# Coupling products written across partition halves, in the first feed-forward of a fused two-layer kernel

**Trace summary.** How to read it: one execution, slowest core, us unless ns; L and a number is a source line. 1 busy time by engine, 2 the same in 40 slices (tenths; PEclk the granted TensorE clock), 3 DMA queues, 4 the chain that set the end, 5 groups by cost and what they waited for, 6 DMA issues and landing times.

```text
span 375.0 us, 5747 instructions
## 1 busy us (share of the span) xinstructions
PE 345.5 (92%) x2019; PEld 245.0 (65%) x2019; DVE 291.2 (78%) x637; ACT 230.7 (62%) x323; POOL 66.6 (18%) x108
## 2 busy tenths in 40 slices
PE   0899999999998786997979999999999999999996
PEld 0576868778783221594437777777777778885655
DVE  3759787677754499775699999899989998639763
ACT  1354434334307655656597888888888888655461
POOL 3470010010001000047022300403242214001000
PEclk9999999999999999999998999999999999999999
DMA  6500000000000000000000000000000000000101
GB/s 186 146 3 2 0 3 1 2 0 2 0 2 0 1 0 0 2 1 2 0 0 2 1 0 2 0 0 0 0 0 0 0 0 2 0 3 0 30 28 56
DMA packets 10100, 4.43 MB, mean 12 GB/s; under 512 B 4056, under 2 KB 9952, under 8 KB 10080
## 3 DMA queue, kind: packets, MB, share of 16 engines
q1 hardware_dynamic: 9360, 4.10, 4.0%
q10 hardware_dynamic: 720, 0.07, 0.1%
HBM read 3.12 MB, written 1.05 MB: 11 GB/s over the span
## 4 chain that ended last, share of the span: by engine, by line
PE 78%; DVE 11%; ACT 7%; issue 2%; DMA 1%; POOL 0%; DVEq 0%
PE b L1505 15%; PE sc L1487 13%; PE b L1298 8%; PE turn L1496 7%; PE sc L1273 7%; PE sc L1546 3%; PE turn L1563 2%; PE b L1563 2%; DVE nrm L801 2%; PE turn L1285 2%; PE b L1285 2%; DVE band L983 1%; PE turn L1246 1%; PE b L1546 1%; DVE st L788 1%
## 5 line engine op out<-in xcount | busy, mean ns | idle before, releaser
L1505 PE MATMUL b<-v,pT 128*128 128x128 f32 x512 | 63.4, 278 | 0.0
L1505 PEld LDWEIGHTS b<-v,pT 128*128 128x128 f32 x512 | 60.8, 195 | 0.6 <-issue 0.5
L1046 DVE TENSOR_SCALAR band<-scores 128x2048 uint8<-128x2048 f32 (+1 forms) x51 | 57.0, 1172 | 1.3 <-ACT scores L650 1.3
L1487 PE MATMUL sc<-ybuf,qbuf 128*128 128x512 f32 x120 | 54.0, 592 | 0.0
L650 ACT ACTIVATE scores<-sc 128x1024 f32<-128x1024 f32 x32 | 32.6, 1024 | 18.9 <-PE sc L1487 15.9
L1496 PEld LDWEIGHTS turn<-ident,probs 128*128 128x128 f32 x256 | 30.0, 144 | 11.9 <-issue 7.4
L1298 PE MATMUL b<-v,pT 128*128 128x128 f32 x272 | 36.3, 280 | 1.0 <-DVE pT L897 0.9
L1496 PE MATMUL turn<-ident,probs 128*128 128x128 f32 x256 | 34.1, 277 | 3.2 <-ACT pT L704 1.6
L1487 PEld LDWEIGHTS sc<-ybuf,qbuf 128*128 128x128 f32 x120 | 21.8, 190 | 22.5 <-issue 22.5
L1098 DVE CUSTOM_DVE_ANT_0 probs<-mult,scores 128x2048 f32<-128x2048 uint8 x16 | 36.4, 2274 | 0.0
L704 ACT ACTIVATE pT<-turn 128x1024 f32<-128x1024 f32 x32 | 32.7, 1022 | 6.0 <-PE turn L1496 6.0
(11 more groups left out here) (268 smaller groups left out, 601.3 us busy)
## 6 DMA issues: line engine op xcount, KB each, us to landing
xres<-in_L_attn_x SPq DMA_DIRECT2D x4, 256.0 KB, 7.4
out<-xres SPq DMA_DIRECT2D x4, 256.0 KB, 2.3
wmod<-in_L_wmod SPq DMA_DIRECT2D x2, 192.0 KB, 5.3
wmod<-in_L_wmod SPq DMA_DIRECT2D x1, 384.0 KB, 7.5
wfc_raw<-in_L_ffn_w_fc SPq DMA_DIRECT2D x4, 64.0 KB
wpr_raw<-in_L_ffn_w_proj SPq DMA_DIRECT2D x1, 256.0 KB
wqkv<-in_L_attn_W_qkv SPq DMA_DIRECT2D x1, 192.0 KB, 4.4
wqkv_raw<-in_L_attn_Wq SPq DMA_DIRECT2D x1, 64.0 KB, 3.3
```

Source lines behind the costliest of these rows:

```text
L1046: last = nc.vector.tensor_scalar(steps8[:, k, a:b], scores[:, u, a:b], BAND_EDGES[k] / SCALE1, float(BAND_FLIPS[k]), ALU.is_ge, ALU.mult)
L1487: last = mm(bank[c], qbuf[:, u, :], kT[:, c * C:(c + 1) * C], start=True, stop=True)
L1505: last = mm(bank[6 + u][:, 0:P], pT[:, k // TPC, k % TPC, :], v[:, k, :], start=(k == 0), stop=(k == T - 1))
```

**Old kernel.**

| what | value |
| --- | --- |
| time, median of 3 runs | 380.05 us (376.93 to 380.06) |
| the profiled execution | 376.94 us, span 375.0 us |
| granted TensorE clock, mean | 0.995 of full speed |
| busy, share of the span | PE 92%, DVE 78%, ACT 62%, POOL 18% |
| the chain that ended last, by engine | PE 78%, DVE 11%, ACT 7%, issue 2% |

**Computes.**

```python
def _twist(x):
    o_r, o_i, p_r, p_i = jnp.split(x, 4, axis=-1)
    return jnp.concatenate([p_r, -p_i, -o_r, o_i], axis=-1)

gf = _global_net(x.mean(axis=1, keepdims=True), ...)      # sigmoid, one value
out = x
for _ in range(3):
    tf = _coupling_net(out, ...)      # 128 -> 128 -> 64 -> 32 -> 1; gelu, gelu, gelu, sigmoid
    combined = 0.7 * gf + 0.3 * tf
    coupling = 0.1 + adaptive_range * (combined - 0.5) * 2.0
    out = out + coupling * _twist(out)
```

**Modification.** The array vT and everything that made and kept it go. The product of coupling and twisted state is now taken from the state itself: two instructions for each chunk, each on 64 partitions, read one half of the partitions and write the other. The signs are in cpl_a and cpl_b, by a column turn_sign. For the chunks of r = 0 ScalarE makes the coupling right after each tanh; for r = 1 VectorE still does. TensorE gets two groups of three 128x128 products per cycle whose results nobody reads, and the order of the work ahead of the cycles changes. The diff, cut to its core:

```diff
@@ setup @@
-        twist = sb("twist", [P, P])
+        turn_sign = sb("turn_sign", [P, 1])
+        cpl_a2 = sb("cpl_a2", [P, 1])
...
-        vT = qT
-        loss = sign[:, 0, :, :].rearrange("p b t -> p (b t)").bitcast(F32).rearrange("p (r u t) -> p r u t", r=2, u=2)
+        scalars_ready = sem("scalars_ready")
@@ GpSimd: +1 on partitions 32..95, -1 on the others, in place of the twist matrix @@
-            pool.memset(twist[:, :], 0.0)
+            pool.memset(turn_sign[:, :], 1.0)
...
-            for j0, src, sgn in ((0, 64, 1.0), (32, 96, -1.0), (64, 0, -1.0), (96, 32, 1.0)):
-                pool.affine_select(out=twist[:, j0:j0 + 32], in_=twist[:, j0:j0 + 32],
-                                   compare_op=ALU.not_equal, fill=sgn, base=-src,
-                                   pattern=[[-1, 32]], channel_multiplier=1)
+            pool.affine_select(out=turn_sign[:, :], in_=turn_sign[:, :], compare_op=ALU.is_ge, fill=-1.0,
+                               base=-P // 4, pattern=[[0, 1]], channel_multiplier=1).then_inc(pool_chain, 1)
+            pool.wait_ge(pool_chain, 4 + G)
+            pool.affine_select(out=turn_sign[:, :], in_=turn_sign[:, :], compare_op=ALU.is_ge, fill=-1.0,
+                               base=3 * P // 4 - 1, pattern=[[0, 1]], channel_multiplier=-1)
@@ ScalarE @@
-            def fetch_twisted(k):
-                act.wait_ge(tw_psum, k + 1)
-                nc.scalar.activation(vT[:, k * C:(k + 1) * C], bank[TWIST_BANK[k]], ACT.Copy).then_inc(tw_ready, 1)
...
-            fetch_twisted(0)
-            fetch_twisted(1)
             gelu1(1, 0, 0)
             gelu1(1, 1, 0)
-            fetch_twisted(2)
             fetch_side(T + 3)
-            fetch_twisted(3)
+            gelu2(1, 0)
             gelu1(0, 0, 0)
-            gelu2(1, 0)
...
                 gelu3(0, cyc)
-                tanh_z(0, cyc)
+                for u in range(2):
+                    tanh_z0(u, cyc)
+                    act.wait_ge(y_ready[0], cyc * 2 + 2)
+                    act.wait_ge(th_ready[0], cyc * 2 + (u + 1))
+                    nc.scalar.activation(cpl[:, 0, u, :], th[:, 0, u, :], ACT.Identity, bias=cpl_a[:, :],
+                                         scale=cpl_b[:, :]).then_inc(cpl_ready, 1)
+
+            act.wait_ge(scalars_ready, 1)
...
-            for u in range(2):
-                act.wait_ge(th_ready[0], 2 * (CYCLES - 1) + (u + 1))
-                nc.scalar.activation(th[:, 0, u, :], th[:, 0, u, :], ACT.Identity, bias=cpl_a[:, :],
-                                     scale=cpl_b[:, :]).then_inc(cpl_ready, 1)
@@ VectorE: the factor and the offset of the coupling take the sign @@
-                nc.vector.tensor_scalar(cpl_b[:, :], arange[:, :], 0.3, None, ALU.mult)
+                dve.wait_ge(consts_ready, 1)
+                nc.vector.tensor_scalar(cpl_b[:, :], arange[:, :], turn_sign[:, :], 0.3, ALU.mult, ALU.mult)
...
-            link(nc.vector.tensor_scalar(cpl_a[:, :], cpl_a1[:, :], 0.1, None, ALU.add))
+            link(nc.vector.tensor_scalar(cpl_a2[:, :], cpl_a1[:, :], 0.1, None, ALU.add))
+            nc.vector.tensor_scalar(cpl_a[:, :], cpl_a2[:, :], turn_sign[:, :], None, ALU.mult).then_inc(scalars_ready, 1)
+            dve.wait_ge(scalars_ready, 1)
-            dve.wait_ge(tw_ready, G)
...
+            def turn_state(r, u, state_k):
+                for a, b in ((0, P // 2), (P // 2, P)):
+                    last = nc.vector.tensor_tensor(gain[a:b, r, u, :], cpl[P - b:P - a, r, u, :], state_k[P - b:P - a, :],
+                                                   ALU.mult)
+                return last
+
             def couple(r, cyc, at):
                 for u in range(2):
                     k = chunk_of(r, u)
-                    coupling(r, u, cyc)
-                    dve.wait_ge(dve_chain, at + (2 * u + 1))
-                    nc.vector.tensor_tensor(gain[:, r, u, :], cpl[:, r, u, :], vT[:, k * C:(k + 1) * C], ALU.mult)\
-                      .then_inc(dve_chain, 1)
-                    dve.wait_ge(dve_chain, at + (2 * u + 2))
+                    if r == 1:
+                        coupling(r, u, cyc)
+                        dve.wait_ge(dve_chain, at + (2 * u + 1))
+                    else:
+                        dve.wait_ge(cpl_ready, cyc * 2 + (u + 1))
+                    turn_state(r, u, state(cyc, k)).then_inc(dve_chain, 1)
+                    dve.wait_ge(dve_chain, at + ((2 * u + 2) if r == 1 else (u + 1)))
                     nc.vector.tensor_tensor(state(cyc + 1, k), state(cyc, k), gain[:, r, u, :], ALU.add)\
                       .then_inc(y_ready[r], 1)
 
-            def lose(r, cyc, at):
-                for u in range(2):
-                    ins = nc.vector.tensor_tensor(loss[:, r, u, :], cpl[:, r, u, :], state(cyc, chunk_of(r, u)),
-                                                  ALU.mult)
-                ins.then_inc(dve_chain, 1)
-                dve.wait_ge(dve_chain, at)
-                for u in range(2):
-                    k = chunk_of(r, u)
-                    vs = vT[:, k * C:(k + 1) * C]
-                    ins = nc.vector.tensor_tensor(vs, vs, loss[:, r, u, :], ALU.subtract)
-                ins.then_inc(dve_chain, 1)
...
-                couple(0, cyc, cyc * 12 + (base + 4))
-                lose(1, cyc, cyc * 12 + (base + 9))
-                lose(0, cyc, cyc * 12 + (base + 11))
+                couple(0, cyc, cyc * 6 + (base + 4))
...
-                nc.vector.tensor_tensor(gain[:, r, u, :], (cpl if g < 2 else th)[:, r, u, :],
-                                        vT[:, g * C:(g + 1) * C], ALU.mult).then_inc(gain_ready, 1)
+                turn_state(r, u, yT_last[:, g * C:(g + 1) * C]).then_inc(gain_ready, 1)
@@ TensorE @@
-            def twisted(k):
-                mm(bank[TWIST_BANK[k]], twist[:, :], yT[:, k * C:(k + 1) * C], start=True, stop=True)\
-                  .then_inc(tw_psum, 1)
...
-            pe.wait_ge(tw_ready, G - 1)
+            pe.wait_ge(wv1T_ready, 1)
+            layer1(1, 0, 0)
+            layer1(1, 1, 0)
+            pe.wait_ge(attn_added, T)
+            side_job(T + 3)
             layer2(1, 0)
+            pe.wait_ge(wmoe_ready, 1)
+            layer1(0, 0, 0)
             context_layer(0)
-            pe.wait_ge(tw_ready, G)
+            pe.wait_ge(side_ready, QKV_JOBS + G)
             layer1(0, 1, 0)
...
+            def stay_warm(b, n):
+                for _ in range(n):
+                    mm(bank[b][:, 0:P], ident[:, :], ident[:, :], start=True, stop=True)
+
...
                 layer3(0, cyc)
+                stay_warm(6, 3)
                 layer4(0, cyc)
+                stay_warm(0, 3)
```

More of the change, by code:

```diff
@@ L263, in build @@
         y_ready = [sem(f"y_ready{r}") for r in range(2)]
-        tw_psum = sem("tw_psum")
-        tw_ready = sem("tw_ready")
         ctx_ready = sem("ctx_ready")
@@ L314, in build @@
         HALVES = S // HALF
-        TWIST_BANK = (6, 5, 7, 1)
         CONTEXT_BANK = 7
@@ L423, in ln_rstd @@
                 pool.tensor_scalar(veps[:, s], mv[:, s, 1], LN_EPS, None, ALU.add).then_inc(pool_chain, 1)
-                pool.wait_ge(pool_chain, n + (3 if ph == 0 else 4))
+                pool.wait_ge(pool_chain, n + (3 if ph == 0 else 5))
                 pool.tensor_tensor(rstd[:, s], veps[:, s], neghalf[:, :], ALU.pow).then_inc(rstd_ready, 1)
@@ L466, in last_rstd @@
                 pool.tensor_tensor(veps[:, s], mv[:, s, 1], epsilon[:, :], ALU.add).then_inc(pool_chain, 1)
-                pool.wait_ge(pool_chain, g + (3 * G + 4))
+                pool.wait_ge(pool_chain, g + (3 * G + 5))
                 pool.tensor_tensor(rstd[:, s], veps[:, s], neghalf[:, :], ALU.pow).then_inc(rstd_ready, 1)
@@ L598, in tanh_z, with tanh_z0 @@
                       .then_inc(th_ready[r], 1)
-            fetch_twisted(0)
-            fetch_twisted(1)
+            def tanh_z0(u, cyc):
+                act.wait_ge(z_psum[0], cyc * 2 + (u + 1))
+                nc.scalar.activation(th[:, 0, u, :], bank[6 + u], ACT.Tanh, bias=cb4h[:, :], scale=0.5)\
+                  .then_inc(th_ready[0], 1)
             gelu1(1, 0, 0)
             gelu1(1, 1, 0)
-            fetch_twisted(2)
             fetch_side(T + 3)
-            fetch_twisted(3)
+            gelu2(1, 0)
             gelu1(0, 0, 0)
-            gelu2(1, 0)
             act.wait_ge(gc_psum, 1)
@@ L980, in couple @@
                     k = chunk_of(r, u)
-                    coupling(r, u, cyc)
-                    dve.wait_ge(dve_chain, at + (2 * u + 1))
-                    nc.vector.tensor_tensor(gain[:, r, u, :], cpl[:, r, u, :], vT[:, k * C:(k + 1) * C], ALU.mult)\
-                      .then_inc(dve_chain, 1)
-                    dve.wait_ge(dve_chain, at + (2 * u + 2))
+                    if r == 1:
[5 more added lines that the diff above has]
+                    dve.wait_ge(dve_chain, at + ((2 * u + 2) if r == 1 else (u + 1)))
```

(26 more changed lines are left out.)

**Estimate beforehand.** It took VectorE's chunks alternating with a chain through TensorE and ScalarE to bound the 13.38 us cycle. Added 2.5 us in two cycles less 1.8 ahead gave +0.7, so 380.7 us, range 376.8 to 383.6.

**Outcome.** Slower: a run takes 1.1% more time than it did.

The changed kernel took 382.04 us (median of 4 runs, 381.09 to 383.63), the kernel before beside it 379.21 us. The ratio on record is 1.0112, with a 95% interval of 1.0069 to 1.0154: slower by 2.8 us by the two medians, by 4.2 us by the ratio.

What follows compares the result with a forecast made beforehand.

Steps and rivals of the forecast that it cites:

- The upkeep of the twisted state was off the path: First feed-forward's coupling cycles: 5.06 of 13.38 us look like upkeep but are also the network chain's time; removal hardly helps.
- The rival: Same cycles: upkeep sets the cycle, two times 5.06 us go, time about 370.7 us; faster by over 1% had 0.09.
- The cycle grows by 1.24 us: Coupling cycles of the first feed-forward: 1.24 us more per cycle, 2.5 us for the two ending in new states.
- four second half products: VectorE's chunks in a cycle: each product becomes two, the second taken at 0.60 us, adding 2.40 us per cycle.
- the two couplings that go to ScalarE: VectorE's chunks in a cycle: two couplings move to ScalarE and give back 0.58 us each, 1.16 us per cycle.
- The assumption that VectorE, like ScalarE, is no faster on 64 partitions: Half products: ScalarE's gelu on 64x512 took 0.68 us, a pair on 128x512 1.27; the same assumed of VectorE.
- Ahead of the cycles 1.8 us fall away: Before the coupling cycles: twist products and their fetches go, an estimated saving of about 1.8 us.
- The dummy products lie in idle time: TensorE: the added dummy matmuls fall in its idle time; no term was added for them in the sum.
- ScalarE has slack for two more instructions: Coupling cycles: ScalarE has slack for its two extra instructions; no time was added for them.
- the third cycle hides the products: Third coupling cycle: its products hide behind TensorE; no time was added for them.

**Why the prediction was right in direction and short in size.**

The forecast was 380.7 us, +0.7, in a range of 376.8 to 383.6, with a chance of 0.82 on a change within 1%. Measured were 382.04 us and a ratio of 1.0112 (1.0069 to 1.0154): in the range and the right way, but the ratio itself lies in the class "slower by over 1%", which had 0.09. The medians differ by 2.8 us; the ratio stands for 4.2.

The main cause of the loss: each product over 128 partitions became two over 64, an instruction on 64 partitions takes as long as one on 128 (0.69 us), and these stand on the chain that sets the cycle. In the changed kernel with one product per chunk, which leaves out the exchange of the quarters, the cycle was 12.82 us instead of 15.21, and at the same mean clock the kernel took about 5.0 us less.

What the change costs in all, with TensorE's clock undisturbed, is 2.0 us: 377.2 us for the changed kernel with TensorE's idle times filled by dummy products, 375.2 for the kernel before. The traces give nearly the same: two cycles each longer by 1.83 us, less 1.80 saved ahead of them, is 1.86. What was measured beyond 2.0 us, 0.8 by the medians and 2.2 by the ratio, goes with falls of TensorE's granted clock, of which the changed kernel had more (0.981 to 0.987 in its four runs).

- **The upkeep of the twisted state was off the path.** Said: its 5.06 us per cycle fill the wait for the network, and taking them away gains nothing. Right. Taken out of the kernel before, it left a wait of 4.95 us and a cycle of 13.35 us instead of 13.38. The rival, that the upkeep sets the cycle and the time falls to about 370.7 us (370.6 by its own terms), is out with that.
- **The cycle grows by 1.24 us.** This is the term that was mis-sized: it grew by 1.83. It was made of 2.40 us for four second half products less 1.16 for the two couplings that go to ScalarE. The second was right: with one product per chunk the four chunks took 7.26 us, 1.14 less than the 8.40 before. The failed step was the first, to take a second half product at the 0.60 us step of a back-to-back pair on 128 partitions: with the half products the four chunks took 10.28 us, 3.02 more than with one. The pair takes 1.39 us, its second half 0.70, four times 2.80; and the two crossed products right behind an addition start after 0.73 us instead of 0.61, which is the other 0.24. The wait behind the chunks was 0.05 shorter. The assumption that VectorE, like ScalarE, is no faster on 64 partitions was right.
- **The second half does not overlap the first.** With the products kept on their own partitions the pair still took 1.38 to 1.39 us, and only the step from addition to product went back to 0.61. The Trainium skill, "VectorE: DVE Perf Modes", section "Two Vector instructions with no wait between them", gives a rule that it calls a model: an instruction starts only when all earlier ones have finished, if its input or its output starts in another group of 32 partitions than the last one's did. The runs agree at all three places: by the rule the second half waits in either form, and it started after 0.70 us; the crossed product behind an addition waits too, and it started after 0.73; the one on the addition's own partitions need not wait, and it started after 0.61.
- **A late start that cost nothing in all.** In the two looped cycles a product behind a coupling started after 0.70 us, where in the kernel before it was 0.58, and the addition behind the product came so much sooner: 0.25 us more and 0.26 less per cycle. It was 0.70 also with one product on 128 partitions. In the third cycle, where the state's address is fixed and not taken from the loop's counter, it was 0.58. That points to the address; it was not tried by itself.
- **Ahead of the cycles 1.8 us fall away.** Right in the profiled execution: from the last weighing of the attention's values to the first coupling 15.22 us instead of 17.02. The prediction gave no sum for it, so that it hit so closely is partly luck, and it put the second layer of the network "behind a fetch" of the twisted state. That wait was long over: the layer's matmuls (119.79 us) stood in TensorE's order behind the last twist product and a layer1, and the first matmul of the context network (120.70) behind them. Now the twist product (0.96 us) is gone and the second layer (0.91) runs in a wait, and the context network starts 8.28 us after the last weighing instead of 10.12. The two were not tried apart. The price: the twist products had kept TensorE busy while it waited for the last chunk. Without them it idles 2.78 us, and in four of the five traces that have this idle time the clock fell to 1.2 GHz there, which made the stage 16.65 to 16.88 us. So most of the saving was given back in those four executions. The prediction did not ask what TensorE's idle time does to its clock.
- **The dummy products lie in idle time.** Right, and they help: without them the kernel took 384.04 us, at mean clocks of 0.964 to 0.978. They are too few for waits that have grown to 1.71 and 1.13 us. With ten more per cycle the trace had no fall in either cycle (15.22 us for the second instead of 16.63) and the median was 380.45 us; with twelve more ahead of the cycles it was 379.52. The Trainium skill, "TensorE: Matmul & The Clock Gate", section "A second HAM failure mode: psum-queue depth-cycling", tells of a kernel whose TensorE idles briefly between groups of matmuls and so loses and regains its clock again and again. The traces here agree in kind, but not each time: the clock was at or near half for 3 to 7 us in such stretches, and 0.5 to 1.7 us were lost each time; in the first cycle of the changed kernel's trace the same waits as in the second left the clock whole.
- **ScalarE has slack for two more instructions, and the third cycle hides the products.** Right. ScalarE's first coupling was done at 131.43 us and VectorE needed it at 133.33; from the third coupling to the end both kernels took the same, 220.65 and 220.54 us.

Two things stay open. One is a fall of the clock at 21 to 25 us, where the change alters only what GpSimd sets up: it is in five of six traces with the products on the state itself and in neither of the two with the twisted array. Since the kernel with both idle times filled runs the same code there and had no fall, and three of its ten runs had none at all, chance is the likelier reading, but with so few traces it isn't shown. The other is why the kernel before without its upkeep, whose TensorE does the same work, had no run at a mean clock of 0.999 or more in ten, where the kernel before had twelve in 35. So TensorE's idle times do not explain the clock of a run alone.

**What to carry to other kernels.**

Work that an engine does while a chain through other engines runs can be free: taking 5.06 us of it away gained nothing here, and what replaces it must not land on the chain. Splitting one instruction on VectorE into two over half the partitions doubled its time (0.69 to 1.39 us), and the halves did not even overlap. Before removing matmuls that seem idle work, look at how long TensorE would then stand still: the clock that it loses can cost nearly what the stage saved (1.4 to 1.7 us of 1.8 here). And compare kernels at the same mean granted clock before naming a cause: here one kernel's median moved by 2.3 us from one sitting to the next.

**What the runs showed of the hardware.**

- Products of float32 on 64x512 took 0.69 us each, as on 128x512; a pair on two halves took 1.39 us, two on 128 partitions back to back 1.29. A product in the partitions of the addition ahead of it started 0.61 us behind that one's start, a crossed one 0.73.
- ScalarE's identity with a factor and an offset per partition stood between tanh and gelu in the loop at 0.81 us, with no table load in the cycles (the loads of that trace start at 3.21, 105.76 and 165.78 us).
- One kernel's time moves in steps with the mean granted clock of the run: 375.2, 376.9, 378.3, 379.9 us at 1.00, 0.995, 0.991 and 0.986, and the changed kernel, which idles TensorE more, sat on higher steps (none of four runs above 0.987, against 12 of 35 at 0.999 or more).
- The same wait does not always bring a fall: TensorE was busy 2.16 of 5 us in both cycles of one execution, and the clock fell behind the second alone.
